# Extra multiplications on TensorE ahead of two stages of a gated attention and feed-forward kernel

### What does this kernel compute?

```python
def act_qdq(x):
    qmax = 2.0 ** (ACT_BITS - 1) - 1.0
    scale = jnp.maximum(jnp.max(jnp.abs(x)) / qmax, 1e-12)
    return jnp.clip(jnp.round(x / scale), -qmax - 1.0, qmax) * scale
...
x = act_qdq(x)
up = act_qdq(x @ lpbq_dequant(w_up).T)
gate = act_qdq(x @ lpbq_dequant(w_gate).T)
sig = fixed_qdq_u16(jax.nn.sigmoid(gate))
gate = act_qdq(gate * sig)
o = act_qdq(gate * up)
return o @ lpbq_dequant(w_down).T
...
x = x + jnp.tanh(g_xattn[0]) * _L0_xattn_ref(_layernorm(x, axis=-1), ctx_1024, mask_BxS2_bk0, ...)
x = x + jnp.tanh(g_ffn[0]) * _L0_ffn_ref(_layernorm(x, axis=-1), L0_ffn_w_gate, L0_ffn_w_up, L0_ffn_w_down)
```

### What was edited?

Two groups of multiplications are added on TensorE. They multiply weights that are already loaded by other loaded weights and write bank 7, which nothing reads. The first 16 wait for the first third of the gate weights and for the first quantised row tile, and stand ahead of the wait for the first turned rows. The other 22 wait until the 44th of the 48 units has been peaked, and stand ahead of the wait for the first product unit. Nothing else is changed.

```diff
+            def keep_running(count, lhs, rhs, bank):
+
+                for _ in range(count):
+                    nc.tensor.matmul(banks[bank][:, :], lhs, rhs, start=True, stop=True)
+
+            pe.wait_ge(ld_wg[0], 4 * 16)
+            pe.wait_ge(xi_ready, at(0))
+            keep_running(16, W[:, 0, 0, 0, :], W[:, 0, 0].rearrange("p k c -> p (k c)"), SPARE)
-            for i in range(3):
+            for i in range(1, 3):
                 pe.wait_ge(ld_wg[i], 4 * 16)
...
             pe.wait_ge(stg_ready, at(2 * CHUNKS * OT - 1))
+            pe.wait_ge(p_peaked, at(UNITS - 5))
+            keep_running(22, WD[:, 0, 0, 0, 0, :], WD[:, 0, :, 0, 0, :], SPARE)
             for o in range(OT):
                 pe.wait_ge(ol_ready, at(o // 2))
```

### What does the profiler show before the change?

How to read it: one execution, slowest core, us unless ns; L and a number is a source line. 1 busy time by engine, 2 the same in 40 slices (tenths; PEclk the granted TensorE clock), 3 DMA queues, 4 the chain that set the end, 5 groups by cost and what they waited for, 6 DMA issues and landing times.

```text
span 1165.8 us, 15400 instructions
## 1 busy us (share of the span) xinstructions
PE 1017.6 (87%) x4830; PEld 488.0 (42%) x4830; DVE 909.8 (78%) x1512; ACT 554.8 (48%) x889; POOL 142.0 (12%) x134
## 2 busy tenths in 40 slices
PE   2989998999399999999999999999100799999998
PEld 2535555555144444444444444444000344444443
DVE  6789898896778888886588889999999934555551
ACT  4354545534023333223499998766799411212220
POOL 2244556555100000000000000000000000000000
PEclk9999999999699999999999999999655799999999
DMA  9865848575846566665989983224897534444440
GB/s 257 259 136 109 226 94 216 119 161 110 204 139 182 187 198 198 180 198 204 237 285 289 303 288 149 108 100 152 202 374 271 181 147 161 174 150 155 157 174 36
DMA packets 203407, 217.68 MB, mean 187 GB/s; under 512 B 145378, under 2 KB 157794, under 8 KB 201314
## 3 DMA queue, kind: packets, MB, share of 16 engines
q1 hardware_dynamic: 201344, 216.57, 61.3%
q10 hardware_dynamic: 2018, 0.59, 0.2%
HBM read 105.98 MB, written 76.55 MB: 157 GB/s over the span
## 4 chain that ended last, share of the span: by engine, by line
PE 69%; DVE 13%; issue 9%; POOL 3%; ACT 3%; DMA 2%; ACTq 0%; SPq 0%; POOLq 0%; DVEq 0%
PE bank L1247 43%; PE bank L1275 19%; PE bank L1289 3%; DVE arena L527 2%; PE bank L1198 2%; PE bank L1169 2%; DMA arena<-arena 2%; DVE arena L383 1%; ACT arena L962 1%; DMA arena<-in_L_xattn_kv_w 1%; DVE arena L507 1%; POOL arena L1327 1%; DVE arena L542 1%; DVE arena L540 1%; POOL arena L1334 1%
## 5 line engine op out<-in xcount | busy, mean ns | idle before, releaser
L1247 PE MATMUL bank<-arena 128*128 x2304 | 500.2, 380 | 15.1 <-DMA arena<-arena 15.1
L1247 PEld LDWEIGHTS bank<-arena 128*128 128x128 f16 x2304 | 226.1, 98 | 289.2 <-issue 19.1
L1048 ACT ACTIVATE arena<-bank,arena 128x512 f32<-128x512 f32 x180 | 126.4, 702 | 196.6 <-PE bank L1247 194.6
L1275 PE MATMUL bank<-arena 128*128 128x512 f16 x1008 | 217.7, 379 | 0.0
L1275 PEld LDWEIGHTS bank<-arena 128*128 128x128 f16 x1008 | 98.6, 98 | 118.9
L1110 ACT ACTIVATE arena<-arena 128x1024 int16<-128x1024 f32 x42 | 48.2, 1149 | 163.7 <-DMA arena<-up_scratch 135.2
L857 DVE SCALAR_TENSOR_TENSOR arena<-arena 128x1024 int16<-128x1024 int16 x48 | 61.4, 1280 | 75.5 <-ACT arena L1110 75.5
L1289 PE MATMUL bank<-arena 128*128 128x512 f16 x144 | 34.1, 402 | 90.1 <-DVE arena L866 90.1
L1198 PE MATMUL bank<-arena 128*128 128x512 f16 x384 | 91.4, 390 | 6.4 <-DMA arena<-arena 6.3
L1169 PE MATMUL bank<-arena 128*128 128x512 f16 x384 | 90.7, 388 | 6.3 <-DVE arena L527 3.3
L666 DVE TENSOR_REDUCE arena<-arena 128x1024 f32 (+1 forms) x48 | 58.4, 1216 | 42.6 <-ACT arena L1048 42.6
(11 more groups left out here) (194 smaller groups left out, 1267.1 us busy)
## 6 DMA issues: line engine op xcount, KB each, us to landing
arena<-up_scratch SPq DMA_DIRECT2D x84, 512.0 KB, 5.0
gate_scratch<-arena SPq DMA_DIRECT2D x48, 512.0 KB, 2.7
arena<-gate_scratch SPq DMA_DIRECT2D x48, 512.0 KB, 5.0
up_scratch<-arena SPq DMA_DIRECT2D x48, 512.0 KB, 3.2
h_scratch<-arena SPq DMA_DIRECT2D x8, 1024.0 KB, 4.5
arena<-h_scratch SPq DMA_DIRECT2D x8, 1024.0 KB, 4.9
arena<-in_x SPq DMA_DIRECT2D x7, 1024.0 KB, 8.7
out<-arena SPq DMA_DIRECT2D x7, 1024.0 KB, 4.4
```

The costliest lines, as they stand in the source:

```text
L1048: nc.scalar.activation(STG[:, k % 3, o % 2, :], banks[o % MM][:, :], ACT.Copy, scale=(u_undo if up else g_undo)[:, o:o + 1]).then_inc(stg_ ...
L1247: last = nc.tensor.matmul(banks[o % MM][:, :], W[:, o, a, k, :], XT[:, cx, x_part, k, :], start=i == 0, stop=i == 3 * KD - 1)
L1275: last = nc.tensor.matmul(banks[par * TPC + tt][:, :], part[:, par, o, tt * P:(tt + 1) * P], WD[:, o // KD, :, a, o % KD, :], start=i == 0 ...
```

### What were the times without the change?

| | |
|---|---|
| time, median of 3 runs | 1167.11 us (1166.96 to 1168.71) |
| the profiled execution's own time | 1167.93 us |
| its span | 1165.8 us |
| TensorE busy | 1017.6 us (87%) |
| VectorE busy | 909.8 us (78%) |
| ScalarE busy | 554.8 us (48%) |
| mean granted clock of TensorE | 0.946 |
| gate and up products (line 1247) on the chain of waits | 43% |
| down products (lines 1275 and 1289) on the chain of waits | 19% and 3% |

### What was expected?

TensorE was taken to bound the kernel at both places. Of a possible 5.7 us, one place's 2.9 us was counted: 1167.1 - 2.9 = 1164.2, with a little less gain 1164.4 us; 8 in 10 between 1161.7 and 1167.4.

### Faster or slower?

Run time stayed within half a per cent, down by 0.3%.

The changed kernel takes 1165.32 us, median of ten runs (1163.24 to 1168.65). Ten runs of the kernel before, taken beside them, have a median of 1169.18 us; the ratio is 0.997, 95% interval [0.9958, 0.9983], which is 2.0 to 4.9 us less. The profiled execution took 1163.87 us with a span of 1161.7 us, 4.1 us under the span before.

What follows compares the result with a forecast made beforehand.

Steps and rivals of the forecast that it cites:

- TensorE bounds both stages, and what it gains there reaches the end: From 320.54 us and again from 910.81 us waits run through TensorE alone; late or slow starts move the end one for one.
- The added work would move no start: Before both real starts: the 16 multiplications end by 319.1 us and the 22 by 910.5, ahead of 320.54 and 910.81.
- The forecast pauses of some 2 us: Before each real start: with an early clock rise the groups end near 318.5 and 908.4 us, then TensorE stands still.
- the 5.6 us read from the kernel before: In the added groups: the time after which the clock was taken to rise, so that both groups end sooner.
- The pauses before the real starts can lose the clock, at one of the two places: At the two real starts: the clock rise is kept at one place and lost or halved at the other.
- The possible gain of 2.8 + 2.9 us: Half the half-speed time at the gate and up and down products' starts; together 5.7 us, all the change can give.
- The sum: Whole kernel: 1167.1 - 2.9 = 1164.2 us, then a little less gain, 1164.4 us.
- the start from 1167.1 us: Whole kernel: the time before the change from which the gain was subtracted, and the time if nothing is won.

Runs made afterwards that it cites:

- second profile of the changed kernel: The whole change, 16 and 22 multiplications, measured again beside the kernel before: 1164.87 us against 1167.45, ratio 0.9984 [0.9975, 0.9993].

### Why was the prediction right in its direction and size, and what it sized too large?

The main cause is TensorE's clock at the two places where its work begins after a long wait. The added multiplications take the half-clock stretch on themselves while TensorE would have stood still, and the real work then starts at 2.4 GHz. In the first profile of the changed kernel the gate and up products took 497.47 us instead of 500.19 and the first chunk's down products 31.25 us instead of 34.08; with the later start (1.22 us) and the time between the two stages (0.28 us) that is the whole difference of the spans, 4.05 us. With the same multiplications issued early, so that 11.68 and 13.47 us without work followed them, the kernel took 1167.74 us against 1167.84 (ratio 0.9999 [0.999, 1.0008]), and the two stages 499.89 and 33.65 us, with the granted clock at 0.50 at both starts: the multiplications themselves give nothing that shows, only the clock that they leave behind does.

- **TensorE bounds both stages, and what it gains there reaches the end: right.** The rest of the down products took 217.57 us in every chain of waits read here, before and after, so nothing was given back later.
- **The added work would move no start: right.** In every profile with a group at its place TensorE had stood idle for 0.86 to 3.32 us when the real work became ready. The forecast pauses of some 2 us were too short for 16 and 22: they were 2.44 to 3.32 us, since the clock rose 2.8 us (from 311.9 to 314.7, second profile of the changed kernel) to 4.7 us (from 899.95 to 904.6, first profile) after the first multiplication of a group, and not after the 5.6 us read from the kernel before.
- **The pauses before the real starts can lose the clock, at one of the two places: right as a mechanism.** In the first profile of the changed kernel neither place lost it; in the second the down products did. The 16 ahead of the gate products kept it in all three profiles that had them at their place, with pauses of 2.60 to 3.24 us. The 22 ahead of the down products kept it in one profile of three (pause 2.44 us) and lost it in two (2.84 and 3.32 us). A lost clock did not undo the gain, since the fall came behind the real start and cost 1.69 us, where a second start that ran at half clock from its beginning cost 2.26 to 2.83 us.
- **The possible gain of 2.8 + 2.9 us: the mis-sized term.** It was read from one execution, and that one is the dearest of those profiled at both places. The loss was half of the time until the clock rose, and this time varies: at the first start it was 5.5 us in the kernel before and 3.0 us in the kernel with the 22 alone, with losses of 2.73 and 1.47 us. Against 497.46 and 31.25 us, four first starts at half clock lost 1.47, 2.43, 2.62 and 2.73 us (mean 2.3), and three second starts 2.26, 2.40 and 2.83 us (mean 2.5); those behind the early groups are counted in. By these means an estimate of 4.8 us is to be had, not 5.7. With longer groups, 24 and 30, the profile shows both places fully repaired, and the kernel took 1164.16 us against 1167.84, 2.6 to 5.5 us less.
- **The time.** The forecast was 1164.4 us, 2.7 us less, with a range of 1161.7 to 1167.4. Measured were 1165.32 us at a ratio of 0.997 [0.9958, 0.9983], and in a second comparison 1164.87 us at 0.9984 [0.9975, 0.9993]. These are 2.0 to 4.9 and 0.8 to 2.9 us less. That the forecast drop lies among them has luck in it. The sum counted 2.9 us for one place and nothing for the other; by the stage times above a repaired first place gives some 2.3 us, and a second place that wins the clock and loses it again still some 0.8 us (2.5 - 1.69), so two errors partly offset. And the start from 1167.1 us was low beside the 1169.18 us that the kernel before took in the same comparison.
- **Which place gives it.** With the 16 alone the ratio was 0.9982 [0.9973, 0.9991], with the 22 alone 0.9996 [0.9986, 1.0005]: of these two only the first place's gain is shown by itself, though the intervals overlap. The three profiles with 22 at the second place fit that, with two clocks lost. But with 30 there instead, and the clock held in its profile, the ratio was 0.999 [0.9981, 0.9999], less than the stage times promise; how much the second place gives in the median stays open.
- **What else varies.** In the eight profiles the gate and up products start between 319.76 and 321.76 us, and 89.98 to 91.20 us pass between them and the down products, with no order by the groups added. This is nearly as much as one place gives, so a gain of this size shows in the lengths of the two stages or in many runs, and not in the spans of two profiles.

What decides whether a pause of 2.4 to 3.3 us loses the clock is not settled by its length alone: 3.24 us kept it at the first place in an execution in which 2.84 us lost it at the second. The Trainium skill's page "TensorE: Matmul & The Clock Gate", section "What's actually happening", says that the clock gate's monitor runs free of the kernel, so that the moment of the rise varies from run to run, by half a microsecond either way. The traces agree that it varies, but by more: from the first multiplication to the full clock passed 5.8 us at the down products of the kernel before, and 2.9 us (900.97 to 903.9) in the group of 22 alone. Whether the same variation decides which pause loses the clock is not shown.

### What carries over to other kernels?

Where TensorE waits long and then starts a stage that it bounds itself, spare multiplications on data already there can take the slow-clock stretch, and the gain is read from that stage's own length in the chain of waits. They must run until shortly before the real start: followed by more than 11 us without work they were worth nothing that shows here, by 2.4 to 3.3 us they failed in two of six profiled starts, by 0.86 to 1.35 us they held in each of three. Size such a gain from several executions, since the loss at one and the same start varied from 1.47 to 2.73 us.

### What was not expected of the hardware?

The clock can fall while TensorE is already working again. With only the 22 multiplications ahead of the down products it was 1.00 through a pause of 3.32 us, fell about 0.1 us behind the real start, and came back at about 914.1 us; in the second profile of the whole change it fell about 1.1 us behind the start. Counted from the end of the added work, the fall came 3.4 us later in the one and 3.9 us later in the other, and 4.7 us later at the second place of the kernel with both groups issued early. So a full clock at the first multiplication does not show that the stage has been saved from the slow one.
